# Scaled linear layer moved into the block of the image/text attention, one core

**Trace summary.** The page is one execution under the profiler, slowest core; times in us unless marked ns, Lnnn a source line. Parts: engine busy times, 40 slices in busy tenths (PEclk is TensorE's granted clock), DMA queues, the critical chain, the costliest instruction groups (busy, mean ns, idle before and its releaser), DMA issues. The chain is left out here.

```text
span 3767.0 us, 63917 instructions
## 1 busy us (share of the span) xinstructions
PE 3499.7 (93%) x23912; PEld 3000.6 (80%) x23912; DVE 2320.0 (62%) x4551; ACT 2246.0 (60%) x5208; POOL 859.6 (23%) x1080
## 2 busy tenths in 40 slices
PE   7859969999999999998799999888999999999989
PEld 5658958888888889887566665577988989889878
DVE  8966767766776676663677777435554555545434
ACT  3326736676676676664476666315666666666643
POOL 0012124222322222220121120203222322223214
PEclk8869979999999999998899999798999999999989
DMA  5215521100010010000200000120010010100001
GB/s 181 88 60 216 183 79 36 59 15 24 15 55 23 21 50 21 18 7 9 100 1 36 36 1 1 73 92 31 21 53 26 29 50 26 53 21 18 13 25 41
DMA packets 59476, 179.58 MB, mean 48 GB/s; under 512 B 6117, under 2 KB 27809, under 8 KB 54177
## 3 DMA queue, kind: packets, MB, share of 16 engines
q1 hardware_dynamic: 53312, 136.10, 10.5%
q0 software_dynamic: 3696, 37.68, 2.7%
q10 hardware_dynamic: 2160, 1.71, 0.2%
HBM read 147.14 MB, written 24.13 MB: 45 GB/s over the span
## 5 line engine op out<-in xcount | busy, mean ns | idle before, releaser
L1175 PE MATMUL ps<-a_v_rows,a_probs 128*128 128x129 f32 (+1 forms) x7168 | 943.1, 276 | 0.5 <-DVE a_o_rows L1509 0.5
L1175 PEld LDWEIGHTS ps<-a_v_rows,a_probs 128*128 128x128 f32 (+1 forms) x7168 | 894.4, 191 | 41.1 <-issue 5.1
L1258 ACT ACTIVATE a_probs<-ps 128x512 f32<-128x512 f32 (+1 forms) x896 | 535.8, 598 | 606.1 <-PE ps L1164 604.9
L1484 DVE TENSOR_REDUCE a_neg<-ps 128x1 f32<-128x1024 f32 (+2 forms) x512 | 540.0, 1056 | 396.8 <-PE ps L1139 396.2
L1268 ACT ACTIVATE ps<-a_negb 128x512 f32<-128x512 f32 (+1 forms) x892 | 536.7, 602 | 58.2 <-DVE a_negb L1499 30.3
L1327 POOL TENSOR_SCALAR a_diag<-ident,a_negmax 128x128 fp32r<-128x128 f32 x256 | 157.5, 615 | 1465.3 <-DVE a_negmax L1492 1463.6
L1160 PE MATMUL ps<-a_qt,a_kt 128*128 128x512 f32 (+1 forms) x896 | 427.9, 478 | 1.4 <-PEq L72 1.4
L1066 PE MATMUL ps<-a_wr,a_ct 128*128 128x256 f32 (+1 forms) x2496 | 364.5, 288 | 19.1 <-DMA a_ct<-ctx_lo 16.8
L1066 PEld LDWEIGHTS ps<-a_wr,a_ct 128*128 128x128 f32 (+1 forms) x2496 | 337.8, 189 | 44.8 <-issue 15.7
L1164 PE MATMUL ps<-a_qt,a_kt 128*128 128x512 f32 (+1 forms) x896 | 355.0, 396 | 0.0
L1162 PE MATMUL ps<-a_qt,a_kt 128*128 128x512 f32 (+1 forms) x896 | 354.0, 395 | 0.0
(11 more groups left out here) (481 smaller groups left out, 6015.1 us busy)
## 6 DMA issues: line engine op xcount, KB each, us to landing
a_wf<-in_a_wq SPq DMA_DIRECT2D x32, 512.0 KB, 3.6
a_wf<-in_a_wo SPq DMA_DIRECT2D x32, 512.0 KB, 3.6
a_ct<-ctx_hi SPq DMA_DIRECT2D x8, 1090.0 KB, 8.0
a_ct<-ctx_lo SPq DMA_DIRECT2D x8, 1090.0 KB, 10.2
f_we<-in_f_experts SPq DMA_DIRECT2D x8, 1088.0 KB, 8.2
a_wf<-in_a_wkv SPq DMA_DIRECT2D x32, 256.0 KB, 2.7
ctx_hi<-a_ct SPq DMA_DIRECT2D x4, 1602.0 KB, 5.4
ctx_lo<-a_ct SPq DMA_DIRECT2D x4, 1602.0 KB, 9.3
```

Source lines behind the costliest of these rows:

```text
L1175: ins = pe.matmul(m.ps[:, 6 + i // 2, (i % 2) * 256:(i % 2) * 256 + VW], probs[0:r, n % 3, i * P:(i + 1) * P], v_rows[g % 2][0:r, t, :], s ...
L1258: act.activation(probs[0:r, n % 3, :], m.ps[0:r, 4 + n % 2, :], ACT.Exp)\
L1484: ins = dve.tensor_reduce(neg2[:, j, r % 2:r % 2 + 1], flat2(m.ps[:, rough_at(task):rough_at(task) + 2, :])[:, 0:e - a0], AX.X, ALU.max, n ...
```

**Starting point.**

| what | value |
|---|---|
| time, median of 3 runs | 3766.49 us (3765.99 to 3766.97) |
| profiled execution, its own time | 3768.75 us |
| its span | 3767.0 us |
| busy over the span | PE 93%, DVE 62%, ACT 60%, POOL 23% |

**Computes.**

```python
# layer 1: a linear layer, its weight scaled by output column, on the normalised rows
x = x + (layernorm(x) @ (weight * scale_weight[:, None]).T + bias)
# layer 2: attention on x, keys and values from 257 image and 1344 text rows of ctx_2048
x = x + image_text_attention(layernorm(x), ctx_2048, q_w, k_w, v_w, k_img_w, v_img_w, o_w, ...)
```

**Modification.**

`scaled_linear` is gone as a stage. Its work stands at the head of the attention's block, so that one barrier, one end of a stage and one start of a block fall away. Its three loads are issued first, and the attention's loads follow at once. Statistics and normalising go by halves of four tiles; the two roots stand on POOL between the attention's fills, and the bias is added to `x` by POOL in one operation of 128x2048 behind both. The products use three PSUM banks in turn instead of eight. The layer's tiles lie in places that the attention fills later (`kt`, `v_rows`, `o_rows`, `o_t`). POOL's fills of `k_st` and `v_rows` come behind the bias. VectorE takes up the attention's first weights (`W`) after the last tile of the layer.

```diff
--- before.py
+++ after.py
@@ -2122,52 +2122,6 @@
                     if b == 0:
                         rows(1)
                         split(1, 2)
-        st.clear()
-
-
-def scaled_linear(nc, m, w):
...
@@ -3037,7 +2991,9 @@
     return first + second, plan, last
-def image_text_attention(nc, m, w):
+def image_text_attention(nc, m, w, linear):
@@ -3099,6 +3055,17 @@
         rs = st.sb("rs", [P, 16])
         ot = [st.sb(f"ot{i}", [P, DC, S], F32R) for i in range(2)]
+        HT = TT // 2
+        lin_rest = [flat2(kt[i][:, :, :])[:, DC * TOK:] for i in range(2)]
+        lin_zt = [flat2(kt[i][:, :, :])[:, 0:DC * TOK].rearrange("p (c n) -> p c n", c=DC) for i in range(2)]
+        lin_wr = [lin_rest[1][:, i * DC * D:(i + 1) * DC * D].rearrange("p (c n) -> p c n", c=DC) for i in range(2)]
+        lin_wf, lin_scale, lin_bias = o_rows, o_t[:, 0:D], o_t[:, D:2 * D]
+        lin_stats, lin_mv, lin_rstd = (st.sb("lin_stats", [P, TT, 6]), st.sb("lin_mv", [P, TT, 2]),
+                                       st.sb("lin_rstd", [P, 2, TT]))
+        lin_in, lin_var, lin_root, lin_z_ok, lin_turned, lin_hi, lin_lo = [
+            st.sem(n) for n in "lin_in lin_var lin_root lin_z_ok lin_turned lin_hi lin_lo".split()]
+        lin_w_full, lin_w_hi, lin_w_lo, lin_biased, lin_ready, lin_done = [
+            st.sem(n) for n in "lin_w_full lin_w_hi lin_w_lo lin_biased lin_ready lin_done".split()]
         w_in = [st.sem(f"w_in{i}") for i in range(4)]
         small_in, ct_in, zeroed, w_hi, w_lo, dstep, pstep = [
             st.sem(n) for n in "small_in ct_in zeroed w_hi w_lo dstep pstep".split()]
@@ -3130,6 +3097,14 @@
             return flat2(probs[k][:, :, :]) if k < 2 else probs[2][:, k - 2, :]
+        def lin_z(t):
+            return v_rows[:, :, :, :].rearrange("p t h v -> p (t h v)")[:, t * D:(t + 1) * D]
+        def lin_bank(t):
+            return m.ps[:, ACC + t % 3, 0:D]
         def quad(g):
             return slice(g % QUADS * QW, (g % QUADS + 1) * QW)
@@ -3167,6 +3142,9 @@
                 def load_weights(k):
                     sp.dma_start(staged(k), w[("wkv_img", "wkv_txt", "wq", "wo")[k]]).then_inc(w_in[k], 16)
+                sp.dma_start(flat2(lin_wf[:, :, :]), linear["w"]).then_inc(lin_in, 16)
+                sp.dma_start(lin_scale, linear["scale"].partition_broadcast(P)).then_inc(lin_in, 16)
+                sp.dma_start(lin_bias, linear["bias"].partition_broadcast(P)).then_inc(lin_in, 16)
                 load_weights(0)
                 load_weights(1)
                 load_context(0)
@@ -3325,8 +3303,33 @@
                                         start=(t == FIRST[kind]), stop=(t == LAST[kind]), skip_group_check=True)
                     ins.then_inc(pv_done, 1)
+                def lin_turn(hf):
+                    for c in range(DC):
+                        for t in range(HT):
+                            pe.wait_ge(lin_z_ok, hf * HT + t + 1)
+                            ins = pe.transpose(m.ps[:, 4 + DC * hf + c, t * P:(t + 1) * P], lin_z(hf * HT + t)
+                                               [:, c * P:(c + 1) * P], m.ident[:, :])
+                        ins.then_inc(lin_turned, 1)
+                def lin_products(t):
+                    pe.wait_ge(lin_w_lo, 1)
+                    pe.wait_ge(lin_lo, DC * (t // HT + 1))
+                    if t >= 3:
+                        pe.wait_ge(lin_done, t - 2)
+                    n = 0
+                    for c in range(DC):
+                        for s, v in ((0, 0), (0, 1), (1, 0)):
+                            ins = pe.matmul(lin_bank(t), lin_zt[s][:, c, t * P:(t + 1) * P], lin_wr[v][:, c, :],
+                                            start=(n == 0), stop=(n == 3 * DC - 1))
+                            n += 1
+                    ins.then_inc(lin_ready, 1)
                 does = {"NX": NX, "QP": QP, "KP": KP, "VP": VP, "KX": KX, "QX": QX, "QB": QB, "R": R, "OX": OX,
                         "OR": OR, "Y": Y}
+                for hf in range(2):
+                    lin_turn(hf)
+                for t in range(TT):
+                    lin_products(t)
                 for kind, to, i in ahead:
                     if kind in does:
                         does[kind](to, i)
@@ -3434,6 +3437,13 @@
                                (norm_w[:, 0, :], "norm_k_img_w"), (norm_w[:, 1, :], "norm_k_w"),
                                (norm_w[:, 2, :], "norm_q_w")):
                     act.dma_start(dst, w[n].partition_broadcast(P)).then_inc(small_in, 16)
+                act.wait_ge(lin_w_full, 1)
+                act.activation(lin_wr[0], lin_wf[:, :, :], ACT.Copy).then_inc(lin_w_hi, 1)
+                for k in range(2 * DC):
+                    hf, c = divmod(k, DC)
+                    act.wait_ge(lin_turned, k + 1)
+                    act.activation(lin_zt[0][:, c, hf * HALF:(hf + 1) * HALF], m.ps[:, 4 + k, :], ACT.Copy)\
+                       .then_inc(lin_hi, 1)
                 for k in range(2):
                     W(0, k)
                 for kind, to, i in ahead:
@@ -3496,10 +3506,20 @@
                 for t, (_a, r, _g) in enumerate(tiles):
                     if r < P:
                         pool.memset(k_rows[:, t, :], 0.0).then_inc(zeroed, 1)
-                pool.memset(k_st[:, :, :, :].bitcast(F32), 0.0).then_inc(zeroed, 1)
+                for hf in range(2):
+                    rows = slice(hf * HT, (hf + 1) * HT)
+                    pool.wait_ge(lin_var, hf + 1)
+                    pool.tensor_tensor(lin_rstd[:, 1, rows], lin_rstd[:, 0, rows], m.nhalf[:, 0:1].to_broadcast([P, HT]),
+                                       ALU.pow).then_inc(lin_root, 1)
                 for i in range(2):
                     pool.memset(q_st[i][:, :, :, :].bitcast(F32), 0.0).then_inc(zeroed, 1)
                     pool.memset(qt[i][:, :, :].bitcast(F32), 0.0).then_inc(zeroed, 1)
+                pool.wait_ge(lin_in, 48)
+                pool.wait_ge(lin_z_ok, TT)
+                pool.tensor_tensor(m.x[:, :, :], m.x[:, :, :], lin_bias.unsqueeze(1).to_broadcast([P, TT, D]), ALU.add)\
+                    .then_inc(lin_biased, 1)
+                pool.memset(k_st[:, :, :, :].bitcast(F32), 0.0).then_inc(zeroed, 1)
+                pool.wait_ge(lin_turned, 2 * DC)
                 pool.memset(v_rows[:, :, :, HDS:VW2], 1.0).then_inc(zeroed, 1)
                 pool.wait_ge(zeroed, ZEROED - 2)
                 pool.memset(k_st[:, 0:FIRST[1], :, NEG:NEG + 1].bitcast(F32), 1.0).then_inc(zeroed, 1)
@@ -3639,6 +3659,47 @@
                 does = {"W": W, "NS": NS, "NZ": NZ, "NL": NL, "QP": QP, "KP": KP, "VP": VP, "ND": ND, "KL": KL, "QL": QL, "R": R,
                         "QX": QX, "QB": QB, "TS": TS, "OX": OX, "OL": OL, "Y": Y}
+                def lin_statistics(hf):
+                    rows = slice(hf * HT, (hf + 1) * HT)
+                    for t in range(hf * HT, (hf + 1) * HT):
+                        ins = dve.bn_stats(lin_stats[:, t, :], m.x[:, t, :])
+                    step(ins)
+                    for t in range(hf * HT, (hf + 1) * HT):
+                        ins = dve.bn_aggr(lin_mv[:, t, :], lin_stats[:, t, :])
+                    step(ins)
+                    dve.tensor_scalar(lin_rstd[:, 0, rows], lin_mv[:, rows, 1], 1e-5, None, ALU.add).then_inc(lin_var, 1)
+                def lin_normalise(hf):
+                    dve.wait_ge(lin_root, hf + 1)
+                    for t in range(hf * HT, (hf + 1) * HT):
+                        dve.tensor_scalar(lin_z(t), m.x[:, t, :], lin_mv[:, t, 0:1], lin_rstd[:, 1, t:t + 1],
+                                          ALU.subtract, ALU.mult).then_inc(lin_z_ok, 1)
+                def lin_rows_low(k):
+                    hf, c = divmod(k, DC)
+                    cols = slice(hf * HALF, (hf + 1) * HALF)
+                    dve.wait_ge(lin_hi, k + 1)
+                    dve.tensor_tensor(lin_zt[1][:, c, cols], m.ps[:, 4 + k, :], lin_zt[0][:, c, cols].bitcast(F32),
+                                      ALU.subtract).then_inc(lin_lo, 1)
+                lin_statistics(0)
+                lin_statistics(1)
+                lin_normalise(0)
+                lin_normalise(1)
+                dve.wait_ge(lin_in, 48)
+                dve.tensor_tensor(lin_wf[:, :, :], lin_wf[:, :, :], lin_scale.unsqueeze(1).to_broadcast([P, DC, D]),
+                                  ALU.mult).then_inc(lin_w_full, 1)
+                lin_rows_low(0)
+                lin_rows_low(1)
+                dve.wait_ge(lin_w_hi, 1)
+                dve.tensor_tensor(lin_wr[1], lin_wf[:, :, :], lin_wr[0].bitcast(F32), ALU.subtract).then_inc(lin_w_lo, 1)
+                lin_rows_low(2)
+                lin_rows_low(3)
+                dve.wait_ge(lin_biased, 1)
+                for t in range(TT):
+                    dve.wait_ge(lin_ready, t + 1)
+                    dve.tensor_tensor(m.x[:, t, :], m.x[:, t, :], lin_bank(t), ALU.add).then_inc(lin_done, 1)
+                dve.wait_ge(lin_done, TT)
```

(3 more changed lines are left out.)

**Outcome.** New time over old: 0.9953, so close to no change.

| kernel | median, us | runs | ratio to before, 95% interval |
|---|---|---|---|
| before | 3766.49 | 3765.99 to 3769.71 | |
| after | 3750.58 | 3746.98 to 3752.11 | 0.9953 [0.9942, 0.9964] |

The change makes the kernel about 16 us faster by the medians, 14 to 22 us by the interval. The profiled execution of after took 3752.11 us, its span is 3750.4 us, 16.6 us less than before's.

The account below looks back on a forecast made before the run. The prediction took copying and a chain of short steps, not TensorE's rate, as the bound. Attention's statistics starting at 1792 instead of 1810.6 us, 3 us for POOL's collision included, would save 18.5 us: 3748 us, range 3742 to 3756.

Parts of the forecast that it names:

- main mechanism: Attention's loads, issued behind the layer's three at 1766.2 us, run beside the layer's work; 18.5 us go, all on the path.
- The copies were said to land last at about 1787 us: Attention's loads: the same 19.5 us plus about 1.4 us for 0.5 MB more put the last landing at about 1787.
- The layer's products were to begin: Linear layer's 48 matmuls: begin at about 1777 to 1780 us, end at 1786 to 1789 at the old 8.68 us.
- without a collision: Attention's statistics, if POOL does not slow VectorE: begin at about 1789 us, after last tile, accumulator clear, two low halves.
- POOL's bias was to hold VectorE: At the low halves of rows and weights: likely collision with POOL's 4 to 5 us bias, given 3 us; start 1792.
- Nothing later was to move: Attention after its statistics begin: arithmetic unchanged, nothing later moves relative to this start.
- The way to the other side: Attention's first 200 us: without the pause, clock 0.86 instead of 0.97 costs over 20 us, ending near 3772; called unlikely.

**Why the prediction was right, and where its terms were off.**

The prediction said 3748 us with a range of 3742 to 3756; measured were 3750.58, against 3766.49 before. Direction and main mechanism held; several terms were off, and their errors partly cancelled.

**The main cause.** The attention's loads are issued when the linear layer begins instead of when it has ended, so that their 19.5 us run beside the layer's work. Held back until the layer was done, in the otherwise changed kernel, they gave 3765.96 us, ratio to before 0.9992 [0.9982, 1.0002], and VectorE's wait of 9.72 us for the last broadcast came back. From the layer's first load (the block's begin) to the attention's first statistics, a stretch that I call the head, it took 44.39 us before, 41.88 in that kernel, and 24.71 in the changed one: 17.17 of the 19.68 us are the early loads, 2.51 the rest of the change. The one block is what lets the loads be issued early; by itself it is worth no more than a part of the 2.51 us.

**The copies were said to land last at about 1787 us, 20.9 us behind the block's begin.** They landed about 22.3 us behind it. The term was 1.4 us too small, without consequence: VectorE was ready only at 24.7 us. A part lies in the begin: over the first 6 us behind the first issue the copies moved at 150 GB/s in the changed kernel, against 209 before, which is about 1 us at 366 GB/s (an estimate); why they start more slowly was not isolated. With POOL's bias and fills moved out of the way VectorE was ready sooner and waited 1.53 us for that very load, the statistics beginning at 23.2 us. In that kernel the copies bound the head, and a shorter layer would not have shortened it.

**The layer's products were to begin 10.8 to 13.8 us behind the block's begin, and end 19.8 to 22.8 us behind it.** They began at 14.14 and ended at 21.4 us: late in the begin for the reason of the next point (with POOL's bias and fills out of the way they began at 10.46), and faster than the 8.68 us of before (7.29), at a granted clock of 0.80 against 0.64. From there the prediction took the early end: 3.3 us of VectorE's work follow the products, so an end at 19.8 to 22.8 gives statistics at 23.1 to 26.1 us without a collision, and it reckoned with 22.8.

**POOL's bias was to hold VectorE, for 3 us.** The mechanism is shown, the size was wrong, and part of the cause was missed. The weight's low half reads two tiles in SBUF; it started at 1779.06 us and ended at 1781.59, 0.55 us after POOL's operation of 4.81 us, which ran from 1776.23 to 1781.04. With the bias on VectorE it took 0.68 us. The low halves of rows, which read one tile from PSUM, kept their pace beside the same operation: two in 1.29 us. By the Trainium skill, page "SBUF — State Buffer", section "Who interferes with whom", VectorE and GpSimd share a pair of SBUF ports under an exclusive lock, and a VectorE instruction with two SBUF inputs contends with a GpSimd one that reads SBUF. The trace agrees, as the end at 0.55 us behind POOL's shows. What I hadn't named is POOL's fills beside the normalisings: 4.68 us for eight with them, 2.83 without. In sum 1.85 + 1.85 = 3.7 us of VectorE's time were held, yet taking the bias away shortened the head by only 0.47 us (24.24), taking bias and fills away by 1.49 (23.22). In the first of these the clock took most of it back: the 48 matmuls took 8.66 us at a granted 0.66, against 7.29 at 0.80. In the second the copies bounded the head; without the wait of 1.53 us for them the statistics would have begun at 21.7 us, 3.0 us sooner than in the changed kernel (an estimate). So the forecast of 3 us fits the bias and the fills together, of which only the bias had been named, and that it fits is luck.

**Nothing later was to move.** That step missed by a little. From the attention's first statistics to its first scores it took 47.9 us before and 49.8 in the changed kernel. The two stretches (length; busy of PE, PEld, DVE, ACT, POOL; granted clock; DMA share; GB/s), before and after:

```profile
1810.60:1858.50 47.90, 39.89 (x239) 31.95 (x239) 41.32 (x92) 18.42 (x55) 9.43 (x17) 0.89 0.00 1
1792.20:1842.00 49.80, 43.53 (x250) 35.68 (x250) 41.41 (x93) 18.50 (x55) 9.12 (x17) 0.84 0.00 1
```

VectorE's work took as long as before (41.3 and 41.4 us); TensorE's took longer, at a lower granted clock. Over all six kernels profiled the stretch is longer the lower its granted clock: 47.5 us at 0.93 with the bias back on VectorE, 47.9 at 0.89 before and with the late loads, 48.6 at 0.86 with the layer in its old form, 49.2 at 0.85 with POOL's fills and bias out of the way, 49.8 at 0.84 in the changed kernel. What sets the clock there was not isolated. The block also began 1.31 us later in the profiled execution than before, although the last products ahead of it started 1.0 us sooner: these 24 took 5.49 us instead of 3.14, at a granted clock of 0.61 there against 1.00. 19.68 - 1.31 - 1.9 = 16.5 us, and the spans differ by 16.6.

**How the sum came out.** The forecast took 1810.6 - 1792 as 18.5 us (it is 18.6) and all of it as gain. The head itself became 19.68 us shorter, 1.1 more than that; the later begin and the slower stretch behind it took 3.2 us away. The two errors have opposite signs and partly cancel.

**The way to the other side, a clock of 0.86 for 200 us, didn't come.** The changed kernel's first 50 us of groups had 0.87 and the next three stretches of 50 us 1.00 each, as before (0.89, then 1.00).

**What to carry to other kernels.**

Where a stage begins with bulk loads and the stage before it is short compute with idle DMA, issue the loads at the short stage's begin, and find room for its tiles in places the next stage fills late; judge the gain by the longer of the two chains, not by their sum. Once the copies are hidden, look at which of them is last and at what the compute still lacks. Here the two chains were 2.4 us apart. With POOL out of the way the compute became 3.0 us shorter (an estimate), but the last copy landed 0.9 us later than in the changed kernel, and the head gained only 1.5 us. As far as this case shows, keep POOL's fills away from VectorE's normalisings of SBUF rows on the path, and POOL's wide operations away from VectorE operations with two SBUF inputs; those that read one tile from PSUM kept their pace beside POOL.

**What the runs showed that I had not expected.**

- Plain fills on POOL stretched VectorE's normalisings of SBUF rows from 2.83 to 4.68 us for eight, although a fill reads nothing.
- A gain ahead of TensorE need not arrive behind it. With the bias moved to VectorE the 48 matmuls started 1.85 us sooner behind the block's begin, but the granted clock rose at about 18.3 us, against 17.1 in the changed kernel; they took 8.66 us at a granted 0.66 instead of 7.29 at 0.80, and the head gained 0.47 us. The earlier start is not all of it: with the loads held back the same matmuls started at 14.13 us, as in the changed kernel (14.14), and took 7.84 us at 0.73. What sets the moment of the rise was not isolated.
- Instructions that no kernel changed put the begin of the block anywhere from 1763.73 to 1767.51 us in the profiled executions. A difference of 1 or 2 us is read from the stretch's own begin, not from the time of the kernel.
